# A two-layer pre-norm decoder on one core: second layers of the last feed-forward stage in another form for the second batch, two operations moved to GpSimd, and turns placed a chunk later

## The chip, the cores and the metric

The kernel runs on one core of a Trainium2 chip. The metric is the device time of one execution in microseconds: the median of three runs is 511.12 (511.1 to 512.3).

## What is computed

The input is x, 2 batches of 512 tokens of 128 features, and a context of 77 rows per batch. Six stages each add their result to x, and each reads a layer-normed x. The kernel calls them A, X, F, D, E and M. The reference, cut to the stages that the change touches:

```python
def _L0_ffn_ref(x, ...):            # stage F: one main network and the 2 best of 8 experts per batch
    main = gelu(x @ W1m + b1m) @ W2m + b2m
    ...
    h = gelu(einsum('bnd,bkdh->bknh', x, W1g) + b1g)
    eo = einsum('bknh,bkhd->bknd', h, W2g) + b2g
    return a * main + (1.0 - a) * einsum('bk,bknd->bnd', gate_w, eo)

def _L1_xattn_ref(...):             # stage E: attention over the 77 context rows, then a layer norm
    ...
    return normed * ln_gamma + ln_beta

def _L1_ffn_ref(x, ...):            # stage M: 8 experts for every token, gated by the 2 best of a router
    ...
    h = gelu(einsum('bsd,edh->bseh', x, w1) + b1)
    expert_out = einsum('bseh,ehd->bsed', h, w2) + b2
    sel = take_along_axis(expert_out, top_i[..., None], axis=2)
    return (top_p[..., None] * sel).sum(axis=2)

x = x + A(norm(x)); x = x + X(norm(x)); x = x + F(norm(x))
x = x + D(norm(x)); x = x + E(norm(x), ctx); x = x + M(norm(x))
```

## The kernel before

Everything is written out as one instruction list per engine, with semaphores between them. x[b] stays in on-chip memory as 128 partitions x 4 tiles x 128 features (512 tokens). A layer norm is four steps with names used in the lists: "stats" (VectorE bn_stats and bn_aggr, then GpSimd makes rstd, function norm), "hat" (VectorE, four tensor_scalar, line 880), "turnx" (the tensor engine turns the four tiles, line 1345, ScalarE copies the result to xT), and "split" (VectorE makes z_hi and z_lo, lines 888 and 890: a rounded fp32r copy and the rest).

The order around the change is written by hand in lists of items: F_ITEMS (line 94) for stage F, D_LATE for what is done between the heads of stage D, M_ITEMS (line 113) for stage M. Each engine runs through the same list and does its own part of each item, so an item's place in the list sets its place in each engine's queue.

**Feed-forward chunks.** A unit is one network (a main network or an expert) for one batch, with 4 chunks of 128 hidden units. "hidden" computes a chunk's hidden layer as 128 hidden units x 512 tokens with three fp32r matmuls (mm3, lines 1336 to 1340: high x high, high x low, low x high). ScalarE applies GELU and writes h_full (line 646), one of four buffers. "output" (line 1377) computes the second layer in fp32 with h_full's 128-token tiles as the stationary operand: four matmuls of 128 columns, giving token rows x features. Each fp32 matmul has two records in the trace. "chunk" n is hidden n+2 followed by output n. Hidden results go through two PSUM banks by turns.

**Stage F** has 6 units, 24 chunks: for each batch the main network and two experts, which SP loads once the gate of the batch is known (value_load of f_idx). Their first layers are split in high and low halves by GpSimd (f_split, lines 509 to 518), which also adds the row of biases to x; VectorE scales the second layers by the gate (f_split, line 937) and the bias. f_out adds the stage's result to x, and D's norm of that batch follows.

**Stage D** is 16 causal heads; stage E and M's router of the first batch are pieces placed between its heads, in the end GELUs too. Projections of a head (project) follow in the next head; that of the last head stands alone before stage M's pairs (line 1800).

**Stage M** has 16 units (8 experts, batch 0 then batch 1), 64 chunks, done in pairs of chunks (m_pair, line 1801: hidden n+2 and n+3, output n and n+1). E and the router of batch 1 are pieces placed one per pair (M_LATE, line 112). After the 4 chunks of a unit, VectorE adds the unit's result to x, times the token's gate (gate_unit, line 1310: four scalar_tensor_tensor with a scalar per partition). The gates of a batch are turned into gT for the bias product (M_gates, M_b2). At the end SP stores x[b].

At the end of E (e_ln_piece, line 975) VectorE normalises (e_on), multiplies with ln_gamma and adds to x.

## Time and profile before

| | us |
|---|---|
| median of the runs | 511.12 |
| the profiled execution's own time | 512.39 |
| its span, first to last instruction | 510.6 |
| tensor engine matmuls, busy | 487.3 (95%) |
| VectorE busy | 309.5 (61%) |
| ScalarE busy | 282.0 (55%) |
| GpSimd busy | 158.2 (31%) |
| mean granted clock | 1.000 |

Busy is the sum of an engine's instruction times, and matmuls overlap in it, so the tensor engine's share says how rarely it has nothing under way, not how fast it works. The start times in the timeline show the pace. In the text M's second batch is chunks 32 to 63, and "pair n" is the pair whose outputs are chunks n and n+1.

### The profile page before, as it was taken

The page shows a single profiled execution, that of the slowest core. Times are in us where ns is not written, and L with a number is a line of the kernel's source. Part 1 is how long each engine was busy: PE and PEld are TensorE (multiplying, and loading weights), DVE is VectorE, ACT ScalarE, POOL GpSimd, SP SyncE. Part 2 cuts the span into 40 slices and gives each one's busy share as a digit, 9 for nine tenths or more (in the row PEclk, how much of TensorE's full clock was granted, in tenths as well). Part 3 has the DMA queues.
Part 4 walks back from the last instruction along what each step waited for, and adds up shares of the span by engine and source line. Part 5 has one row for each costly group of instructions (what it writes and reads, how often), then busy time and mean ns, then how long its engine had stood idle before and what let it go on. Part 6 is the DMA issues. An engine that isn't in the chain of part 4 may idle for free.

```text
span 510.6 us, 8998 instructions
## 1 busy us (share of the span) xinstructions
PE 487.3 (95%) x3156; PEld 416.5 (82%) x3156; DVE 309.5 (61%) x877; ACT 282.0 (55%) x599; POOL 158.2 (31%) x226
## 2 busy tenths in 40 slices
PE   3999999999999999998899999999999999999997
PEld 2787888889888888787787787777767788999996
DVE  5367878777688787733536767686788323652111
ACT  1346676765566766556346555556455347474442
POOL 4225333433533436511532534445351010100000
PEclk9999999999999999999999999999999999999999
DMA  8900000000000021002600000000000000000000
GB/s 217 311 25 1 1 2 1 1 2 1 0 1 2 2 61 33 0 2 75 185 1 1 21 22 23 0 22 22 21 1 2 1 1 1 1 0 22 1 1 22
DMA packets 17586, 14.18 MB, mean 28 GB/s; under 512 B 2915, under 2 KB 14469, under 8 KB 17541
## 3 DMA queue, kind: packets, MB, share of 16 engines
q1 hardware_dynamic: 17541, 13.60, 9.8%
q8 instruction: 26, 0.43, 0.3%
q14 instruction: 19, 0.16, 0.1%
HBM read 13.07 MB, written 0.52 MB: 27 GB/s over the span
## 4 chain that ended last, share of the span: by engine, by line
PE 76%; DVE 12%; ACT 6%; issue 3%; POOL 2%; DMA 1%; DVEq 0%; ACTq 0%; POOLq 0%
PE psum L1334 66%; PE psum L1520 6%; DVE pT_lo L1119 3%; PE psum L1566 3%; DVE neg_max L1096 2%; ACT pT_hi L774 2%; PE psum L1345 1%; DVE xhat L880 1%; ACT h_full L646 1%; DVE bn L869 1%; ACT probs L765 1%; DVE x L1064 1%; POOL rstd L448 1%; DMA x<-x_dram 1%; ACT L646 1%
## 5 line engine op out<-in xcount | busy, mean ns | idle before, releaser
L765 ACT ACTIVATE probs<-psum,neg_max 128x592 f32<-128x592 f32 (+4 forms) x128 | 82.2, 643 | 84.6 <-DVE neg_max L1096 84.4
L1096 DVE TENSOR_REDUCE neg_max<-psum 128x1 f32<-128x592 f32 (+4 forms) x128 | 80.0, 627 | 39.3 <-PE psum L1334 38.0
L492 POOL TENSOR_SCALAR probs<-probs,rdenom 128x589 f32<-128x589 f32 x64 | 49.0, 765 | 93.3 <-DVE rdenom L1113 93.3
L1334 PE MATMUL psum<-k_hi,q_hi 128*128 128x296 f32 (+1 forms) x192 | 70.5, 367 | 2.2 <-ACT probs L765 1.9
L1119 DVE TENSOR_TENSOR pT_lo<-psum,pT_hi 128x512 fp32r<-128x512 f32 (+1 forms) x80 | 53.1, 681 | 25.9 <-ACT pT_hi L774 25.6
L646 ACT ACTIVATE h_full<-psum,M_b 128x512 f32<-128x512 f32 x64 | 43.7, 688 | 45.3 <-PE psum L1334 44.6
L1334 PEld LDWEIGHTS psum<-M_w,h_full 128*128 128x128 f32 x512 | 62.1, 192 | 2.7
L1334 PE MATMUL psum<-M_w,h_full 128*128 128x128 f32 x512 | 62.3, 275 | 0.0
L1334 PE MATMUL psum<-k_hi,q_lo 128*128 128x296 f32 (+1 forms) x192 | 58.6, 305 | 0.0
L1334 PE MATMUL psum<-k_lo,q_hi 128*128 128x296 f32 (+1 forms) x192 | 58.6, 305 | 0.0
L1334 PE MATMUL psum<-z_hi,w_hi 128*128 128x512 f32 x120 | 55.9, 466 | 0.9 <-ACT h_full L646 0.8
L774 ACT CAST pT_hi<-psum 128x512 fp32r<-128x512 f32 (+1 forms) x80 | 45.1, 585 | 9.5 <-PE psum L1520 9.5
L1334 PE MATMUL psum<-pT,values 128*128 128x128 f32 (+3 forms) x128 | 47.6, 454 | 0.3 <-DVE pT L1127 0.3
L1334 PE MATMUL psum<-z_hi,w_lo 128*128 128x512 f32 x120 | 47.3, 394 | 0.0
L1334 PE MATMUL psum<-z_lo,w_hi 128*128 128x512 f32 x120 | 47.3, 394 | 0.0
L1520 PE MATMUL psum<-consts,probs 128*128 128x128 f32 (+1 forms) x320 | 46.3, 274 | 1.0
L1520 PEld LDWEIGHTS psum<-consts,probs 128*128 128x128 f32 (+1 forms) x320 | 38.2, 142 | 9.7 <-DVE pT_lo L1119 2.4
L1318 DVE SCALAR_TENSOR_TENSOR x<-psum,gates,x 128x128 f32<-128x128 f32 x64 | 18.0, 343 | 41.2 <-PE psum L1334 41.1
L487 POOL TENSOR_TENSOR q_lo<-q_full,q_hi 128x512 fp32r<-128x512 f32 x16 | 20.4, 1274 | 72.7 <-ACT q_hi L780 72.7
L1334 PEld LDWEIGHTS psum<-k_hi,q_hi 128*128 128x128 f32 x192 | 36.3, 189 | 7.6 <-ACT probs L765 3.7
L1334 PEld LDWEIGHTS psum<-k_lo,q_hi 128*128 128x128 f32 x192 | 36.5, 190 | 2.5
L1334 PEld LDWEIGHTS psum<-k_hi,q_lo 128*128 128x128 f32 x192 | 36.2, 188 | 0.7
(240 smaller groups left out, 930.5 us busy)
## 6 DMA issues: line engine op xcount, KB each, us to landing
M_w<-M_w_dram SPq DMA_DIRECT2D x8, 256.0 KB, 2.8
F_W1e<-F_W1e_dram SPq DMA_DIRECT2D x4, 256.0 KB, 2.8
F_W2e<-F_W2e_dram SPq DMA_DIRECT2D x4, 256.0 KB, 3.1
x<-x_dram SPq DMA_DIRECT2D x2, 256.0 KB, 3.1
X_WqT<-X_WqT_dram SPq DMA_DIRECT2D x1, 512.0 KB, 7.5
X_WkT<-X_WkvT_dram SPq DMA_DIRECT2D x1, 512.0 KB, 8.8
X_WvT<-X_WkvT_dram SPq DMA_DIRECT2D x1, 512.0 KB, 5.6
X_Wo<-X_Wo_dram SPq DMA_DIRECT2D x1, 512.0 KB, 6.8
```

Source lines behind the costliest of these rows:

```text
L448: g.tensor_tensor(rstd[:, b], var_eps[:, b], minus_half[:], ALU.pow).then_inc(ln_rstd, 1)
L487: g.tensor_tensor(q_lo[p][:], q_full[p][:], q_hi[p][:], ALU.subtract).then_inc(q_ready, 1)
L492: g.tensor_scalar(probs[hd.p][:, i, 0:S + C], probs[hd.p][:, i, 0:S + C], rdenom[:, hd.p, i:i + 1], 1.0, ALU.mult, ALU.mult).then_inc(prob ...
L646: a.activation(h_full[g % 4][:], src, func, bias=bias).then_inc(h_gelu, 1)
L765: a.activation(dst, src, ACT.Exp, bias=neg_max[:, hd.p, i:i + 1], accum_out=sums[:, hd.p, i:i + 1]).then_inc(exp_done, 1)
L774: a.copy(pT_hi[k][0:n, :], bank[X_T[k % 2]][0:n, :]).then_inc(pT_hi_s, 1)
L1096: v.tensor_reduce(neg_max[:, hd.p, i:i + 1], scores, axes, ALU.max, negate=True).then_inc(max_ready, 1)
L1119: v.tensor_tensor(pT_lo[k][0:n, :], bank[X_T[k % 2]][0:n, :], pT_hi[k][0:n, :], ALU.subtract).then_inc(pT_lo_s, 1)
L1318: last = v.scalar_tensor_tensor(x[b][:, i, :], bank[M_Y[u % 2]][:, i * P:(i + 1) * P], gates[b][:, i, e:e + 1], x[b][:, i, :], ALU.mult, A ...
L1334: return nc.tensor.matmul(out, lhsT, rhs, start=start, stop=stop, skip_group_check=True)
L1520: return nc.tensor.transpose(bank[X_T[k % 2]][0:n, i * P:(i + 1) * P], probs[gh % 2][:, i, k * P:k * P + n], ident)
L1566: last = nc.tensor.transpose(bank[D_T[k % 2]][:, i * P:(i + 1) * P], probs[hd.p][:, i, c * P:(c + 1) * P], ident)
```

## The change

1. **Second layers of stage M, batch 1.** The second layer is computed the other way round: the weights are stationary and the hidden layer (512 tokens) moves, as three fp32r matmuls per chunk, giving features x tokens. For this GpSimd splits each expert's w2 in a high and a low half (w2_split, in the pair after the first batch used it); the high half of h is made by VectorE (even chunks) or ScalarE (odd chunks), the low half by VectorE. As tokens now lie along the columns, the gate is a row: gT goes to a DRAM tensor g_rows, and SP loads each expert's row of gates to all partitions (g_bc). VectorE multiplies a unit's result by it (columns_unit), GpSimd sums the products 0 to 6 in y_sum, and the sum and the last product are turned by the tensor engine (m_turn) and added to x (y_add). Batch 0 keeps its form (rows_unit).
2. **End of E.** The product with ln_gamma and the addition to x are done by GpSimd.
3. **Stage F.** F1's turn comes after chunk 5 instead of 4; the add of batch 0 (F_out) and D0's statistics come before F_split 1 1, which GpSimd now does after D0's hat, and the row of biases is an item of its own after it.
4. **Stage M's start.** The last head's projection is inside pair 2, after its hidden chunks; E's statistics of batch 1 come before pair 2 and every later piece of its chain one pair earlier.
5. Buffers of stage D are placed in one arena, so that the new tensors lie over them; some semaphores are merged.

```diff
 X_FILL = [[("hidden", 0)], [("hidden", 1)], [("chunk", 0)], [("chunk", 1)], [("chunk", 2)]]
 F_ITEMS = [
-    ("x_add", "X", 1), ("stats", "F", 1), ("chunk", 3), ("hat", "F", 1), ("chunk", 4), ("turnx", "F", 1),
-    ("chunk", 5), ("split", "F", 1), ("F_gate", 1), *chunks(6, 10), ("F_split", 1, 0), ("chunk", 10),
-    ("F_split", 1, 1), ("chunk", 11), ("F_out", 0), ("chunk", 12), ("stats", "D", 0), ("chunk", 13), ("hat", "D", 0),
-    ("chunk", 14), ("turnx", "D", 0), ("chunk", 15), ("split", "D", 0), ("chunk", 16), ("keys", "D", 0),
+    ("x_add", "X", 1), ("stats", "F", 1), ("chunk", 3), ("hat", "F", 1), ("chunk", 4), ("chunk", 5),
+    ("turnx", "F", 1), ("chunk", 6), ("split", "F", 1), ("F_gate", 1), *chunks(7, 10), ("F_split", 1, 0),
+    *chunks(10, 12), ("F_out", 0), ("stats", "D", 0), *chunks(12, 14), ("hat", "D", 0), ("F_split", 1, 1),
+    ("chunk", 14), ("turnx", "D", 0), ("chunk", 15), ("F_bias", 1), ("split", "D", 0), ("chunk", 16), ("keys", "D", 0),
     ("chunk", 17), ("values", 0), ("queries", 16), ("chunk", 18), ("chunk", 19), ("queries", 17), ("chunk", 20), ("chunk", 21),
     ("scores", 16, 0), ("chunk", 22), ("scores", 16, 1), ("chunk", 23), ("scores", 16, 2), ("scores", 16, 3)]
...
 M_PAIRS = range(2, B * NE * NM, 2)
-M_LATE = {2 * i: items for i, items in enumerate(late_chain(1), 1)}
-M_ITEMS = [("x_add", "D", 1), *late_d[15]]
+M_CHAIN_ITEMS = late_chain(1)
+M_LATE = {2 * i: items for i, items in enumerate(M_CHAIN_ITEMS[1:], 1)}
+Y_OUT = {B * NE * NM - 4: [("y_out", 0)]}
+M_ITEMS = [("x_add", "D", 1), *M_CHAIN_ITEMS[0], *late_d[15]]
 for n in M_PAIRS:
-    M_ITEMS += [("pair", n), *(late_d[16] if n == 2 else []), *M_LATE.get(n, [])]
+    M_ITEMS += [("pair", n), *(late_d[16] if n == 2 else []), *M_LATE.get(n, []), *Y_OUT.get(n, [])]
...
             for k, n in enumerate(("w1_hi", "w1_lo")))
+        free_slots = [PT_AT + i * KB2 for i in (1, 3, 5, 7, 8, 9)] + [VAL_AT + KB2, VAL_AT + 3 * KB2]
+        w2_hi = [at(f"w2_hi{e}", [P, NM, P], free_slots[e], F32R) for e in range(NE)]
+        w2_lo = [at(f"w2_lo{e}", [P, NM, P], XW_AT + e * KB2, F32R) for e in range(NE)]
+        h_hi = [at(f"h_hi{i}", [P, S], Q_AT + i * KB2, F32R) for i in range(4)]
+        h_lo = [at(f"h_lo{i}", [P, S], KEY_AT + i * SX * 4, F32R) for i in range(4)]
+        g_bc = [at(f"g_bc{i}", [P, S], PROB_AT + i * KB2) for i in range(4)]
+        y_sum = at("y_sum", [P, S], PROB_AT + prob_bytes)
...
+            sp.wait_ge(m_gT, 2)
+            sp.dma_start(t["g_rows"], gT[1][:]).then_inc(g_out, 16)
+            sp.wait_ge(g_out, 16)
+            for e in range(NE):
+                if e >= 4:
+                    sp.wait_ge(y_added, NE + e - 3)
+                load(g_bc[e % 4][:], t["g_rows"][e:e + 1].to_broadcast((P, S)), g_ld[e % 4])
+                if e == 3:
+                    sp.wait_ge(y_added, NE)
+                    store(0)
+            sp.wait_ge(x_added, 4)
+            store(1)
             sp.wait_ge(stored, 16 * B)
...
+                    if k:
+                        pool.wait_ge(ln_hat, ln_index("D", 0) + 1)
                 split_hi(F_W1e[b][k][:], k)
                 split_lo(F_W1e[b][k][:], k, 1 + 2 * b + k)
-                if k:
-                    pool.wait_ge(f_bias_s, 2 * b + 2)
-                    add_row(b, f_bias[:, b], "F")
+            def f_add_bias(b):
+                pool.wait_ge(f_bias_s, 2 * b + 2)
+                add_row(b, f_bias[:, b], "F")
             def m_split(n):
...
+            def w2_split(e):
+                pool.wait_ge(y_mm, F_CHUNKS + NM * (e + 1))
+                g.tensor_tensor(flat(w2_hi[e][:]), M_w2[:, e], const("ones", 1).to_broadcast((P, HID)),
+                                ALU.mult).then_inc(w2_hi_s, 1)
+                pool.wait_ge(w2_hi_s, e + 1)
+                g.tensor_tensor(flat(w2_lo[e][:]), M_w2[:, e], flat(w2_hi[e][:]), ALU.subtract).then_inc(w2_ready, 1)
+            def m_pair(n):
+                u = n // NM - 1
+                if n % NM:
+                    return
+                if u < NE:
+                    return w2_split(u)
+                e = u - NE
+                if not 1 <= e <= NE - 2:
+                    return
+                pool.wait_ge(y_added, u + 1)
+                if e > 1:
+                    pool.wait_ge(y_summed, e - 1)
+                g.tensor_tensor(y_sum[:], y_sum[:], y_part[e % 2][:], ALU.add).then_inc(y_summed, 1)
             def f_gate(b):
                 pool.wait_ge(ln_xT, ln_index("F", b) + 1)
...
                 add_row(b, row("ln_beta"), "E")
+            def e_ln_piece(b):
+                pool.wait_ge(e_norm, 5 * b + 5)
+                g.tensor_tensor(e_og[:], e_on[:], row("ln_gamma").unsqueeze(1).to_broadcast((P, NT, P)),
+                                ALU.mult).then_inc(e_scaled, 1)
+                pool.wait_ge(e_scaled, b + 1)
+                pool.wait_ge(x_written[b], W_E_BETA)
+                g.tensor_tensor(x[b][:], e_og[:], x[b][:], ALU.add).then_inc(x_written[b], 1)
             def x_bias():
...
             def m_gelu(n):
-                gelu(F_CHUNKS + n, bank[M_H[n % 2]], ACT.Gelu, M_b1[:, n % (NE * NM):n % (NE * NM) + 1])
+                act.wait_ge(h_mm, F_CHUNKS + n + 1)
+                if n < M_ROWS + 4:
+                    act.wait_ge(y_mm, F_CHUNKS + n - 3)
+                else:
+                    act.wait_ge(h_lo_s, n - 3 - M_ROWS)
+                a.activation(h_full[n % 4][:], bank[M_H[n % 2]], ACT.Gelu,
+                             bias=M_b1[:, n % (NE * NM):n % (NE * NM) + 1]).then_inc(h_gelu, 1)
+                if n >= M_ROWS and n % 2:
+                    act.wait_ge(h_gelu, F_CHUNKS + n + 1)
+                    act.wait_ge(y_mm, F_CHUNKS + n - 3)
+                    a.copy(h_hi[n % 4][:], h_full[n % 4][:]).then_inc(h_hi_act, 1)
...
                     last = v.tensor_scalar(e_on[:, i, :], bank[LATE_BANK[b]][:, i * P:(i + 1) * P], mv[:, b, i, 0:1],
                                            rstd[:, b, i:i + 1], ALU.subtract, ALU.mult)
                 last.then_inc(e_norm, 1)
-                dve.wait_ge(e_norm, 6 * b + 5)
-                v.tensor_tensor(e_og[:], e_on[:], row("ln_gamma").unsqueeze(1).to_broadcast((P, NT, P)),
-                                ALU.mult).then_inc(e_norm, 1)
-                dve.wait_ge(e_norm, 6 * b + 6)
-                dve.wait_ge(x_written[b], W_E_BETA)
-                v.tensor_tensor(x[b][:], e_og[:], x[b][:], ALU.add).then_inc(x_written[b], 1)
             done = [0]
...
+            def high_half(n):
+                dve.wait_ge(h_gelu, F_CHUNKS + n + 1)
+                dve.wait_ge(y_mm, F_CHUNKS + n - 3)
+                v.tensor_copy(h_hi[n % 4][:], h_full[n % 4][:]).then_inc(h_hi_dve, 1)
+            def low_half(n):
+                if n % 2:
+                    dve.wait_ge(h_hi_act, (n - M_ROWS) // 2 + 1)
+                    dve.wait_ge(y_mm, F_CHUNKS + n - 3)
+                else:
+                    dve.wait_ge(h_hi_dve, (n - M_ROWS) // 2 + 1)
+                v.tensor_tensor(h_lo[n % 4][:], h_full[n % 4][:], h_hi[n % 4][:], ALU.subtract).then_inc(h_lo_s, 1)
+            def halves(n):
+                if n % 2 == 0:
+                    high_half(n)
+                low_half(n)
             def d_scores(gh, j):
                 max_scores(gh, j)
...
-                                                  gates[b][:, i, e:e + 1], x[b][:, i, :], ALU.mult, ALU.add)
+                    last = v.scalar_tensor_tensor(x[0][:, i, :], tile_of(M_Y[u % 2], i), gates[0][:, i, u:u + 1],
+                                                  x[0][:, i, :], ALU.mult, ALU.add)
                 last.then_inc(y_added, 1)
-            def m_chunk(n):
-                if n % NM == 0 and n:
-                    gate_unit(n // NM - 1)
-            do["pair"] = m_chunk
+            def columns_unit(e):
+                dve.wait_ge(y_mm, F_CHUNKS + NM * (NE + e + 1))
+                dve.wait_ge(g_ld[e % 4], 16 * (e // 4 + 1))
+                dst = y_part[e % 2] if e else y_sum
+                if e >= 3:
+                    dve.wait_ge(y_summed, e - 2)
+                v.tensor_tensor(dst[:], bank[M_Y[e % 2]], g_bc[e % 4][:], ALU.mult).then_inc(y_added, 1)
+            def unit(u):
+                rows_unit(u) if u < NE else columns_unit(u - NE)
+            def m_pair(n):
+                if n % NM == 0:
+                    unit(n // NM - 1)
+                for m in range(max(n + 2, M_ROWS), min(n + 4, M_CHUNKS)):
+                    halves(m)
+            def y_add(part):
+                dve.wait_ge(y_turned, part + 1)
+                dve.wait_ge(x_added, part + 2)
+                v.tensor_tensor(x[1][:], tiled(bank[M_T[part]]), x[1][:], ALU.add).then_inc(x_added, 1)
+            do["pair"], do["y_out"] = m_pair, y_add
             follow(do, M_ITEMS)
-            gate_unit(B * NE - 1)
+            unit(B * NE - 1)
+            y_add(1)
...
                 u = n // NM
+                e, m, i, y = u % NE, n % NM, n % 4, bank[M_Y[u % 2]]
                 if n == 0:
                     pe.wait_ge(m_w2_ld, 16)
                 if n == NM:
-                    pe.wait_ge(b2_added, 1)
-                if n % NM == 0 and u >= 2:
+                    pe.wait_ge(x_added, 1)
+                if m == 0 and u >= 2:
                     pe.wait_ge(y_added, u - 1)
-                output(F_CHUNKS + n, M_w2[:, u % NE, (n % NM) * P:(n % NM + 1) * P], M_Y[u % 2], n % NM == 0,
-                       n % NM == NM - 1)
+                if u < NE:
+                    return output(F_CHUNKS + n, M_w2[:, e, m * P:(m + 1) * P], M_Y[u % 2], m == 0, m == NM - 1)
+                if m == 0:
+                    pe.wait_ge(w2_ready, e + 1)
+                pe.wait_ge(h_hi_act if n % 2 else h_hi_dve, (n - M_ROWS) // 2 + 1)
+                mm(y, w2_hi[e][:, m, :], h_hi[i][:], m == 0, False)
+                mm(y, w2_lo[e][:, m, :], h_hi[i][:], False, False)
+                pe.wait_ge(h_lo_s, n - M_ROWS + 1)
+                mm(y, w2_hi[e][:, m, :], h_lo[i][:], False, m == NM - 1).then_inc(y_mm, 1)
+            def m_turn(part):
+                if part:
+                    pe.wait_ge(y_added, B * NE)
+                else:
+                    pe.wait_ge(y_summed, NE - 2)
+                src = y_part[(NE - 1) % 2] if part else y_sum
+                for i in range(NT):
+                    last = nc.tensor.transpose(tile_of(M_T[part], i), src[:, i * P:(i + 1) * P], ident)
+                last.then_inc(y_turned, 1)
             def m_chunk(n):
...
                 d_weigh(gh, 3)
-            project(2 * HEADS - 1)
             def m_pair(n):
                 for m in range(n + 2, min(n + 4, M_CHUNKS)):
                     m_hidden(m)
+                if n == 2:
+                    project(2 * HEADS - 1)
                 m_output(n)
                 m_output(n + 1)
-            do["pair"] = m_pair
+            do["pair"], do["y_out"] = m_pair, m_turn
             follow(do, M_ITEMS)
+            m_turn(1)
...
```

The list of tensors gets g_rows, 8 x 512, internal to the device. The new h_hi, h_lo, g_bc, y_sum and y_part lie over buffers of stage D.

## Rows read from the trace of the kernel before

**Rows 1.** Stage table: us; PE PEld DVE ACT POOL busy; clock, DMA

```profile
470.00:480.00 10.00, 10.00 (x70) 9.11 (x69) 2.26 (x8) 4.13 (x6) 0.00 (x0) 1.00 0.00 0
```

**Rows 2.** Timeline of PE in M: start us, us, engine, line, operation

```profile
471.30 1.95 PE L1334 MATMUL psum<-M_w,h_full 128*128 128x128 f32 x16
473.01 0.48 PE L1334 MATMUL psum<-z_hi,w_hi 128*128 128x512 f32 x1
473.33 0.39 PE L1334 MATMUL psum<-z_lo,w_hi 128*128 128x512 f32 x1
...
474.49 1.95 PE L1334 MATMUL psum<-M_w,h_full 128*128 128x128 f32 x16
```

**Rows 3.** Timeline of PE, a hidden chunk straight after X's last fp32r weighing

```profile
225.77 0.40 PE L1334 MATMUL psum<-z_hi,w_hi 128*128 128x512 f32 x1
226.01 0.39 PE L1334 MATMUL psum<-z_lo,w_hi 128*128 128x512 f32 x1
```

**Rows 4.** By line: durations ns min/median/max, first and last start, forms

```profile
L888 DVE CAST z_hi<-xT x8: 415/422/631, 32.6 to 445.6; 128x512 fp32r<-128x512 f32 x8
L890 DVE TENSOR_TENSOR z_lo<-xT,z_hi x8: 691/693/1644, 33.1 to 446.1; 128x512 fp32r<-128x512 f32 x8
L780 ACT CAST q_hi<-q_full x16: 617/618/621, 260.7 to 378.8; 128x512 fp32r<-128x512 f32 x16
L646 ACT ACTIVATE h_full<-psum,M_b x64: 681/688/702, 393.2 to 503.2; 128x512 f32<-128x512 f32 x64
```

**Rows 5.** Groups of GpSimd by form: busy us, mean ns, idle before

```profile
L502 POOL TENSOR_TENSOR w_lo<-M_w,w_hi 128x512 fp32r<-128x512 f32 x8 | 10.5, 1308 | 0.1
L496 POOL TENSOR_TENSOR w_hi<-M_w,consts 128x512 fp32r<-128x512 f32 x8 | 8.3, 1043 | 0.0
```

**Rows 6.** Timeline of the start, where VectorE and GpSimd overlap

```profile
6.56 1.11 DVE L880 TENSOR_SCALAR xhat<-x,mv,rstd 128x128 f32<-128x128 f32 x4 [0.34 <-POOL rstd L448]
7.93 2.06 DVE L880 TENSOR_SCALAR xhat<-x,mv,rstd 128x128 f32<-128x128 f32 x4 [0.26 <-POOL rstd L448]
8.64 1.27 POOL L453 TENSOR_TENSOR x<-x,rows 128x512 f32<-128x512 f32 x1 [0.74 <-DMA rows<-rows_dram]
10.07 1.26 POOL L453 TENSOR_TENSOR x<-x,rows 128x512 f32<-128x512 f32 x1 [0.16 <-DVE xhat L880]
10.09 1.33 DVE L1191 COPY a_mask<-consts 128x128 f32<-128x128 f32 x1
```

**Rows 7.** Timeline of stage F, the chains to the turns of F1 and D0

```profile
228.46 0.69 DVE L1052 TENSOR_TENSOR x<-psum,x 128x512 f32<-128x512 f32 x1 [4.86 <-PE psum L1334]
233.06 0.66 PE L1345 MATMUL psum<-consts,xhat 128*128 128x128 f32 x4 [1.47 <-DVE xhat L880]
243.50 1.38 DVE L940 SCALAR_TENSOR_TENSOR f_bias<-F_b2e,f_g,f_bias 128x128 f32<-128x128 f32 x1
245.84 0.68 DVE L950 TENSOR_TENSOR x<-psum,x 128x512 f32<-128x512 f32 x1
248.17 1.28 POOL L453 TENSOR_TENSOR x<-x,f_bias 128x512 f32<-128x512 f32 x1
252.03 0.66 PE L1345 MATMUL psum<-consts,xhat 128*128 128x128 f32 x4 [1.77 <-DVE xhat L880]
```

**Rows 8.** Timeline of PE between D and M: the last projection

```profile
399.57 1.16 PE L1334 MATMUL psum<-D_Wo,uT 128*128 128x128 f32 x8 [0.68 <-ACT uT L795]
```

**Rows 9.** Timeline of VectorE, the last gated adds

```profile
506.82 1.13 DVE L1318 SCALAR_TENSOR_TENSOR x<-psum,gates,x 128x128 f32<-128x128 f32 x4 [3.83 <-PE psum L1334]
```

**Rows 10.** Timeline of PE in head 28, scores that waited for ScalarE

```profile
371.16 0.33 PE L1334 MATMUL psum<-k_hi,q_hi 128*128 128x128 f32 x1 [0.21 <-ACT probs L765]
```

**Rows 11.** Timeline of M: E's rstd of batch 1, and M1's turn

```profile
434.92 0.20 POOL L544 TENSOR_TENSOR rstd<-rstd,e_rsum 128x4 f32<-128x4 f32 x1
444.38 0.60 PE L1345 MATMUL psum<-consts,xhat 128*128 128x128 f32 x4
```

**Rows 12.** DMA issues: count, KB each, median us to landing

```profile
M_w<-M_w_dram SPq DMA_DIRECT2D x8, 256.0 KB, 2.8
```

122 lines of the change are left out of this document (66 added, 56 removed).

## The prediction

> **What bounds the kernel now.** First come the waits of the tensor engine and the stage table, then the timeline. In the second feed-forward stage the tensor engine is busy all of every ten microseconds at the full granted clock, while VectorE works 2.26, ScalarE 4.13 and GpSimd nothing [rows 1]. What counts there is how closely matmuls start behind each other. The timeline shows the pattern of a pair of chunks [rows 2]: six fp32r matmuls of 512 columns (two hidden chunks) and then 16 records of fp32 matmuls of 128 columns (the second layers of two chunks). A pair takes 474.49 - 471.30 = 3.19 us. The 16 records take 473.01 - 471.30 = 1.71; the first fp32r matmul after them takes 473.33 - 473.01 = 0.32; the other five take (474.49 - 473.33) / 5 = 0.232 each. Elsewhere the kernel waits in few places, which the edits touch: the turn of F1 idles 1.47 and that of D0 1.77 in the first feed-forward stage [rows 7], and the last projection idles 0.68 [rows 8].
>
> **Second layers of the second batch (saves 4.6).** Each chunk's four fp32 matmuls (eight records) become three fp32r matmuls of 512 columns with the weights stationary. Where a hidden chunk follows fp32r matmuls of another product, its first matmul takes 226.01 - 225.77 = 0.24 [rows 3], so the 0.32 at the switch goes too. A pair is then 12 x 0.232 = 2.78, 0.40 less. Of the 14 pairs from chunk 32 to 58 two still follow fp32 transposes or bias matmuls and gain 0.32: 12 x 0.40 + 2 x 0.32 = 5.4. The last four chunks save 4 x (0.855 - 0.696) = 0.6 and the switch 0.1.
>
> Does the rest keep up with 2.78? VectorE does for each pair one cast (0.42), two subtractions (0.69 each) [rows 4] and half a product with the gates (half of 0.68, as the add at 245.84 [rows 7]): 2.15. ScalarE does two GELUs (0.69 each) and one cast (0.62): 2.0 [rows 4]. By order of time: the GELU of the first hidden chunk of a pair ends some 1.6 after the pair starts, the second at 2.3, its cast at 2.9, its low half at 3.6. The output that reads it comes at 2.78 + 1.39 + 0.70 + 0.46 = 5.3, so there are 1.7 us of cover; if that went, each microsecond beyond would be paid in each of 15 pairs. The hidden bank is free at 1.6, needed at 2.78. GpSimd's adds of y_sum (six, about the 1.29 of a subtraction [rows 5]) come every second pair.
>
> The gates' rows: once ScalarE has copied gT, a 16 KB store and a broadcast load of 256 KB follow. A load of 256 KB lands after 2.8 [rows 12]; with as much for the store it is 5.6. The first product is two pairs and the bias matmuls away (about 6.5), and a further 1.7 would be hidden by the cover above. Cost 0, bounds 0 to 2. SP issues these when its expert loads are long done, and only its own stores are queued behind.
>
> The end is longer. Now: last matmul, four gated adds, store; the adds start at 506.82 and take 1.13 [rows 9]. Then: one product (0.68), four transposes (0.66) and one add (0.68), all as in [rows 7], and two more handoffs of 0.04: 2.1, that is +1.0. The first turn, of y_sum, stands ahead of the last two chunks: four fp32 records of 0.107 (1.71 / 16), 0.43, with the 0.1 of a switch; GpSimd's last sum is ready about 2.9 after the pair starts, the pair ends at 2.78: +0.1. Together -5.4 - 0.7 + 1.0 + 0.6 = -4.5.
>
> **Turns a chunk later in the first feed-forward stage (saves 2.5).** Chunk 5 goes ahead of F1's turn. The turn is at 233.06 after 1.47 of idle, a chunk costs half a pair, 1.59, so the turn stays where it is and one chunk is done before it. That alone gives nothing if D0's turn stays at 252.03. Its chain starts with the add at 245.84. F1's chain, from add (228.46) to turn (233.06), took 4.60; D0's took 252.03 - 245.84 = 6.19, since GpSimd had the split of the last expert and the bias row (248.17, 1.28) ahead of its norm [rows 7]. Both are now behind the norm. The add now precedes the scaling of the second expert: it waits for chunk 11, done 1.47 earlier, and for VectorE, which ends the first expert's bias at 243.50 + 1.38 = 244.88 [rows 7]. So the turn is at 244.9 + 4.6 = 249.5, 2.5 earlier. Tensor work of the chunks ahead ends near 248.6, so about 0.9 of idle stays. Bounds: 0 (the turn stays at 252.03) to 3.2 (both idles gone). Late next: the last expert's split starts only after the norm's hat, 249.4, and takes 1.04 + 1.31 [rows 5], ready at 251.8; it is needed by chunk 20's hidden layer, over 5 us later. VectorE's keys of D0 come after it, up to 1 us later relative to the turn than before, with one chunk between; I count 0, bounds 0 to +1.
>
> **Last projection inside pair 2 (saves 0.7).** The 0.68 of waiting for uT [rows 8] is filled with two hidden chunks (1.48). Bounds 0 to 0.8. The residual of batch 1 comes some 2.5 later relative to the pairs, while its chain starts one pair (3.19) earlier in the list.
>
> **Scale and sum at the end of E by GpSimd (saves 0.2).** VectorE loses two operations of about 0.68 (the add at 245.84 [rows 7] has their size); in head 28 the engine behind it made the tensor engine wait 0.21 [rows 10]. GpSimd needs about 1.29 each. M's statistics of batch 0 follow in the middle of that head, and VectorE stands before them until GpSimd is done, with score reductions and the causal head's adds queued behind; what is ahead of them (a reduction, a query, a copy, a reduction) covers that. Bounds -0.2 to +1.3.
>
> **Collisions on the second batch's chain (costs 1.0).** GpSimd now splits w2 in every second pair of the first batch: eight times 1.04 + 1.31 [rows 5]. VectorE's hat tiles, 1.11 alone, took 2.06 when a GpSimd add overlapped them, 0.95 more, and its copy at 10.09 ended with the GpSimd operation that started at 10.07 [rows 6]; the longest z_lo was 1.64 against 0.69 [rows 4]. Two hats stand directly behind a GpSimd norm that is followed by such a split: E1 and M1. E1: pair 2's hidden chunks and the projection take 2.5; then VectorE adds the residual (1.13, as the gated adds of [rows 9]), copies a column, and statistics, norm and hat take 4.60 - 0.69 = 3.9, so the hat ends at 7.8 after the pair's start; the turn comes after the outputs (1.7), the bias (eight records, 0.9) and pair 4 (3.2), at 8.3: slack 0.5. M1: in the trace rstd of E is done at 435.12 and M1's turn is at 444.38 [rows 11]; in the new order a split of w2 (2.35) and E's two operations (2.6) follow on GpSimd, to 440.1, and 3.9 more make 444.0: slack 0.4. One blocked tile in each costs 0.95 - 0.5 and 0.95 - 0.4: 1.0. The lower bound is 0; the upper, both operations of the split ahead of each hat as that copy was, is 2 x 2.35 - 0.9 = 3.8. The Trainium skill, "SBUF — State Buffer", section "SBUF: two separate sides", says that VectorE and GpSimd take a shared pair of ports exclusively for a whole instruction, and the loser fully blocks. The trace agrees with its 2.06. Taken at its word for both halves of each split, it would give that upper bound where I take 1.0.
>
> **The sum.** -4.5 - 2.5 - 0.7 - 0.2 + 1.0 = -6.9. The profiled execution took 512.39 around a span of 510.6, so it would be 505.5. The runs' median is 511.12, 1.27 below the profiled one; the same difference gives 504.2.
>
> **Rivals.**
> (a) The first stage does not move: D0's turn stays bound by a chain, now by VectorE's shared work. For it: VectorE and GpSimd are both busy from 243.5 to 249.5 [rows 7]. Against it: GpSimd's 1.59 of extra queue is simply gone. 504.2 + 2.5 = 506.7.
> (b) The second layers of batch two are bound by making the halves, and a pair stays at 3.19. For it: VectorE's 2.15 becomes 2.8 if every second subtraction takes the 1.64 of [rows 4]. Against it: the cover of 1.7. The 6.1 of the pairs are lost, the longer end stays: 504.2 + 6.1 = 510.3, no change.
> (c) Slower: GpSimd's splits hold up VectorE's part of the second batch's chain at each of the five places where the tensor engine stands directly behind it (turns of E1 and M1, e_p, gates, first product with gates), each by a whole split: 5 x 2.35 = 11.8 instead of 1.0. It decides from the point where a place has under 0.7 of slack. For it: [rows 6], and the gates are just in time now. Against it: at three of the five no split is due in those pairs. 504.2 + 10.8 = 515.0.
>
> **Chances.** Forecast 0.77, (a) 0.09, (b) 0.07, (c) 0.06, else 0.01. Within 0.3% (1.5 us) a measurement of this kernel can't be told from no change. Faster: forecast and (a), 0.87; same: (b), 0.07; slower: (c), 0.06. Of the forecast's own bounds the collisions (+2.8), the gates (+2) and the halves push up, and the first stage (-0.7) and the collisions (-1.0) down: 502.3 to 507.8, which takes in (a).
>
> **What would show it.** A pair of the second batch at 2.8 instead of 3.19, with three 512-column matmuls per chunk. D0's turn 2 to 3 us earlier. No wait for uT before the last projection. The turns of E1 and M1 with idle before them, ended by xhat, and xhat rows over 334 ns. Between the last matmul of chunk 63 and the store about 2.1 us. A wait on h_lo or h_hi in the second batch would make the second term wrong; an idle of over 1 us ahead of the first product would make the gates' cost wrong.

## The result, and the profile after

The changed kernel takes 508.96 us (median of 6 runs, 508.3 to 509.9); the kernel before took 512.28 beside it (6 runs). The ratio is 0.9937, 95% interval 0.9922 to 0.9951: faster, but only by 0.6%, or 3.3 us, where 6.9 was forecast, and outside the range of 502.3 to 507.8. Of the 4.8 us between the forecast 504.2 and 508.96, 1.2 stand in the kernel before, whose median was 511.12 when the forecast was made and 512.28 beside the change. Executions of the kernel before differ: those with a clock on record took 510.7 to 512.1 where its mean was 0.999 or 1.000 (one 513.5) and 513.0 to 515.9 where it was 0.993 to 0.997, so a microsecond or two between a kernel and the kernel before says little on its own. The profiled execution took 509.89 around a span of 508.0, so the span is 2.6 shorter than before.

Laid on the trace of before at fixed points, most of the gain is there and then goes in one stretch. Measured from the start, the turn of D0 comes 3.3 us earlier, pair 4 of stage M 5.2 earlier (400.20 against 405.36), but pair 36, in which the second batch's second layers are under way, 1.3 us later (464.76 against 463.45). So 6.5 us are lost between about 400 and 465, although the first two pairs in the new form already gain 0.7 there. The 12 pairs behind it gain 4.8, and the longer end gives back 0.9: -5.2 + 6.5 - 4.8 + 0.9 = -2.6.

What worked comes first. This is the timeline of TensorE in the second batch, to be read against [rows 2]:

```profile
475.88 0.40 PE L1445 MATMUL psum<-z_hi,w_hi 128*128 128x512 f32 x1
...
477.74 0.39 PE L1445 MATMUL psum<-h_lo,w_hi 128*128 128x512 f32 x1
...
478.67 0.40 PE L1445 MATMUL psum<-z_hi,w_hi 128*128 128x512 f32 x1
```

A pair takes 478.67 - 475.88 = 2.79 instead of 3.19. The turn of D0, to be read against the last line of [rows 7]:

```profile
248.69 0.66 PE L1456 MATMUL psum<-consts,xhat 128*128 128x128 f32 x4 [0.44 <-DVE xhat L959]
```

It was at 252.03. The two traces already differ by 0.5 at the start of this stage (a hidden chunk at 227.66 against 228.18), so the change gives 2.8. The last projection (399.57 after a wait of 0.68 in [rows 8]) is at 396.34 without a wait.

What did not work shows in the stage table of the changed kernel (columns as in [rows 1], against which the last line is to be read):

```profile
430.00:440.00 10.00, 7.30 (x53) 6.59 (x51) 6.90 (x16) 2.75 (x4) 8.27 (x9) 1.00 0.00 0
440.00:450.00 10.00, 9.85 (x59) 9.08 (x60) 2.81 (x10) 4.71 (x7) 0.28 (x2) 0.83 0.01 2
450.00:460.00 10.00, 8.55 (x57) 7.43 (x56) 9.18 (x35) 9.11 (x13) 4.46 (x4) 1.00 0.01 2
470.00:480.00 10.00, 10.00 (x45) 8.13 (x44) 9.22 (x13) 6.92 (x11) 2.58 (x2) 1.00 0.16 55
```

TensorE works 7.30 of the ten microseconds from 430, and in the next ten its mean granted clock is 0.83. The idle times, from TensorE's timeline:

```profile
404.45 0.66 PE L1456 MATMUL psum<-consts,xhat 128*128 128x128 f32 x4 [0.80 <-DVE xhat L959]
440.15 0.66 PE L1456 MATMUL psum<-consts,xhat 128*128 128x128 f32 x4 [2.86 <-DVE xhat L959]
457.45 0.60 PE L1545 MATMUL psum<-consts,gates 128*8 128x128 f32 x4 [1.45 <-DVE gates L1116]
```

These are the turns of E1 and M1 and the transposes of the gates. Behind the first stand VectorE and GpSimd at 401, behind the second at 435 (L959 is the hat, L570 and L573 are the two operations of a split of w2, L616 the sum at the end of E):

```profile
401.41 1.04 POOL L570 TENSOR_TENSOR w_hi<-M_w,consts 128x512 fp32r<-128x512 f32 x1
401.48 2.92 DVE L959 TENSOR_SCALAR xhat<-x,mv,rstd 128x128 f32<-128x128 f32 x4 [0.48 <-POOL rstd L482]
402.53 1.27 POOL L573 TENSOR_TENSOR w_lo<-M_w,w_hi 128x512 fp32r<-128x512 f32 x1
...
431.35 1.28 POOL L616 TENSOR_TENSOR x<-e_og,x 128x512 f32<-128x512 f32 x1
...
434.03 0.19 POOL L480 TENSOR_SCALAR var_eps<-mv 128x4 f32<-128x4 f32 x1 [1.41 <-DVE mv L952]
434.31 1.02 POOL L482 TENSOR_TENSOR rstd<-var_eps,minus_half 128x4 f32<-128x4 f32 x1
435.30 1.04 POOL L570 TENSOR_TENSOR w_hi<-M_w,consts 128x512 fp32r<-128x512 f32 x1
435.36 4.74 DVE L959 TENSOR_SCALAR xhat<-x,mv,rstd 128x128 f32<-128x128 f32 x4 [0.41 <-POOL rstd L482]
436.42 1.26 POOL L573 TENSOR_TENSOR w_lo<-M_w,w_hi 128x512 fp32r<-128x512 f32 x1
437.64 1.04 POOL L570 TENSOR_TENSOR w_hi<-M_w,consts 128x512 fp32r<-128x512 f32 x1
438.76 1.26 POOL L573 TENSOR_TENSOR w_lo<-M_w,w_hi 128x512 fp32r<-128x512 f32 x1
```

The four tiles of a hat, 1.11 alone [rows 6], take 2.92 beside two operations of GpSimd and 4.74 beside four. In the second case GpSimd runs the splits of experts 4 and 5 one straight after the other. Expert 4's had been free since about 431, but in GpSimd's list it stands behind M1's norm. This norm was late: it waited 1.41 us for VectorE's statistics, and these for the sum that GpSimd ended at 432.6. By the time that split was done, unit 5's chunks had freed expert 5's w2 as well. The view of the hat's line in that stretch (durations in ns, shortest, median and longest) shows how it goes:

```profile
L959 DVE TENSOR_SCALAR xhat<-x,mv,rstd x4: 1059/1246/1422, 435.4 to 438.7; 128x128 f32<-128x128 f32 x4
```

Every tile of 0.34 us lasts about as long as one GpSimd operation (1.04 or 1.26): four tiles beside four operations, the engines taking turns.

### The profile page after: what moved, and what is told of

It reads as the page before. It is cut to its first block, busy times and chain, and to the rows that moved or that the text cites. A ratio compares the mean times of both kernels' runs of the same rounds, so it can differ in the third digit from the quotient of the medians.

```text
span 508.0 us, 8822 instructions
## 1 busy us (share of the span) xinstructions
PE 483.1 (95%) x3004; PEld 407.5 (80%) x3004; DVE 347.3 (68%) x899; ACT 291.6 (57%) x615; POOL 189.3 (37%) x252
## 4 chain that ended last, share of the span: by engine, by line
PE 73%; DVE 15%; ACT 4%; issue 3%; POOL 2%; DMA 1%; SPq 0%; ACTq 0%; DVEq 0%; POOLq 0%
PE psum L1445 63%; PE psum L1630 6%; PE psum L1676 3%; DVE pT_lo L1192 3%; DVE xhat L959 2%; DVE neg_max L1169 2%; ACT pT_hi L853 1%; PE psum L1456 1%; DVE bn L948 1%; DVE x L1137 1%; POOL rstd L482 1%; ACT probs L844 1%; DMA F_b2e<-F_b2e_dram 1%; DMA x<-x_dram 1%; ACT h_full L736 1%
## 5 line engine op out<-in xcount | busy, mean ns | idle before, releaser
L1445 PEld LDWEIGHTS psum<-M_w,h_full 128*128 128x128 f32 x256 | 32.3, 198 | 1.5
L1445 PE MATMUL psum<-M_w,h_full 128*128 128x128 f32 x256 | 32.4, 280 | 0.0
L1445 PEld LDWEIGHTS psum<-z_hi,w_hi 128*128 128x128 f32 x120 | 22.7, 189 | 9.8 <-ACT probs L844 4.6
```

The lines of the kernel that those rows point to most:

```text
L1445: return nc.tensor.matmul(out, lhsT, rhs, start=start, stop=stop, skip_group_check=True)
```

## The experiments

The theory was: GpSimd's splits of w2 stand beside the hats and the gates' chain, each GpSimd operation holds one VectorE instruction, and the idle time behind M1's hat also costs clock. The rivals: the second batch's chain is late by itself (it starts a pair earlier, and GpSimd has E's end to do), or the gain of the new second layers is smaller than the pair suggests.

The kernels were measured in three groups, each beside the kernel before: guard_hats, guard_all, w2_act_dve and rows_both (the kernel before 513.68), then e_end1_vector, f_order_alone, late_m1_4 and w2_late67 (511.99), then w2_behind_gates, w2_act_dve again, projection_alone and e_end_vector (513.84). The changed kernel was in none of them. Where its 508.96 is set against an experiment, the difference of the medians can be off by a microsecond or more, as the kernel before's own medians are. The ratios to the kernel before, and the two traces between the same pairs, stand beside it.

**guard_hats: the splits wait for the hats.**

```diff
             def w2_split(e):
+                if e == 0:
+                    pool.wait_ge(ln_hat, ln_index("E", 1) + 1)
+                if e == 4:
+                    pool.wait_ge(ln_hat, ln_index("M", 1) + 1)
                 pool.wait_ge(y_mm, F_CHUNKS + NM * (e + 1))
```

> The changed kernel with two waits more on GpSimd: the split of w2 for expert 0 waits for E1's rows to be normalised (hat), that of expert 4 for M1's. Theory (GpSimd's splits hold VectorE, and the long idle time of TensorE behind M1's hat brings the granted clock down): the four tiles of E1's hat take 1.1 us instead of 2.92 and those of M1's 1.1 instead of 4.74; TensorE's idle time before the turns of E1 (0.80) and M1 (2.86) goes, and the granted clock of 440 to 450 us is 1.00 instead of 0.83 (another 1.6). 0.80 + 2.86 + 1.6 = 5.3 off the 508.96 of the changed kernel: 503.7. Rival (the second batch's chain is late by itself, since it starts a pair earlier and GpSimd also scales and sums E's end): the hats get short, but TensorE still stands over 1.5 us before M1's turn, and the time is 507 or more.

Measured: 504.2 (503.7 to 506.4; ratio 0.9821, interval 0.9788 to 0.9854). From its trace, the hat's line around M1 and around E1, GpSimd and the stage table:

```profile
L963 DVE TENSOR_SCALAR xhat<-x,mv,rstd x4: 337/342/347, 434.0 to 434.8; 128x128 f32<-128x128 f32 x4
L963 DVE TENSOR_SCALAR xhat<-x,mv,rstd x4: 339/340/346, 401.2 to 401.9; 128x128 f32<-128x128 f32 x4
435.19 1.04 POOL L574 TENSOR_TENSOR w_hi<-M_w,consts 128x512 fp32r<-128x512 f32 x1 [1.23 <-DVE xhat L963]
440.00:450.00 10.00, 9.96 (x70) 8.99 (x69) 5.88 (x33) 8.70 (x11) 2.82 (x3) 1.00 0.01 2
```

The tiles are back at 0.34 us, TensorE has no idle time before either turn, and the granted clock is 1.00. The same work, the same engines, two waits more, 4.8 us less by the medians. The ratios' intervals do not touch, and between the starts of pairs 4 and 36 the trace has 58.84 us instead of 64.56, 5.7 less. The rival of a chain late by itself falls for E1 and M1.

**guard_all: the gates too.** The names m_rl, m_s and m_og below are tiny steps (4 to 32 columns) of VectorE's chain that makes the gates.

```diff
+                if e == 6:
+                    pool.wait_ge(m_chain, M_CHAIN + M_CHAIN_D)
+                if e == 7:
+                    pool.wait_ge(m_gates, 2)
```

> guard_hats with two waits more: the split of expert 6 waits for the language probabilities' chain (m_d), that of expert 7 for the second batch's gates. Theory: the steps m_rl and m_og, which took 1.14 and 1.03 us beside GpSimd, take what they took before, and TensorE's idle time before the gates' transposes falls from 1.45 to about 0.3: 1.15 under guard_hats, 502.5. Rival (the gates are late because VectorE has more of its own work there): under 0.4 between the two kernels, and the idle time stays above 1.0.

Measured: 504.14 (503.9 to 504.8), no gain over guard_hats; the 1.15 expected did not come. Its trace:

```profile
448.59 0.79 DVE L1115 TENSOR_SCALAR m_s<-m_e 128x4 f32<-128x4 f32 x1 [0.46 <-ACT m_e L772]
...
450.98 0.60 PE L1553 MATMUL psum<-consts,gates 128*8 128x128 f32 x4 [0.71 <-DVE gates L1124]
451.30 3.11 DVE L1371 TENSOR_TENSOR h_lo<-h_full,h_hi 128x512 fp32r<-128x512 f32 x2
454.46 0.51 PE L1453 MATMUL psum<-h_lo,w_hi 128*128 128x512 f32 x1 [0.34 <-DVE h_lo L1371]
```

The idle time at the gates halves (0.71 instead of 1.45), but the splits only move: expert 6's now stands beside m_s, and expert 7's beside the first two low halves, which take 3.11 instead of 1.29, so that the column product waits 0.34. VectorE is busy 9.56 of the ten microseconds from 450, held time included. Here the guards chose another victim and did not remove one.

**w2_act_dve: the halves of w2 by ScalarE and VectorE.**

```diff
 # ScalarE, after the GELUs of pair 4u+4
+                    a.copy(flat(w2_hi[u][:]), M_w2[:, u]).then_inc(w2_hi_s, 1)
 # VectorE, after unit u's sum
+                        v.tensor_tensor(flat(w2_lo[u][:]), M_w2[:, u], flat(w2_hi[u][:]),
+                                        ALU.subtract).then_inc(w2_ready, 1)
 # GpSimd
-                    return w2_split(u)
+                    return
```

> The changed kernel with the halves of w2 made by ScalarE (copy) and VectorE (subtract) behind each unit's sum; GpSimd splits nothing in this stage. Theory: no GpSimd instruction stands beside the hats and the gates, so both hats take 1.1 us; E's end starts 2.3 us earlier on GpSimd; the price is 0.69 of VectorE's time per unit, behind the unit's sum (0.69 x 1 in the gates' path at most). Time 502 to 503, clock 1.00 in 440 to 450. Rival (the load of the chain's engines counts, whoever carries it): TensorE still stands 1.5 us or more before the turns of E1, M1 and the gates together, time 505 or more.

Measured: 503.11 (501.9 to 503.3; ratio 0.9778, interval 0.9750 to 0.9806), and 502.89 when it was run again. From 400 to 470 TensorE waits 0.59 at the gates and 0.27 at 419, and nowhere else; the clock is 1.00 throughout. Eight splits that cost GpSimd 8 x 2.35 cost the two other engines 8 x (0.62 + 0.69), and none of it is on the path but some of that 0.59.

**rows_both: the first part of the change undone.**

```diff
-                if u < NE:
+                if u < 2 * NE:
                     return output(F_CHUNKS + n, M_w2[:, e, m * P:(m + 1) * P], M_Y[u % 2], ...)
 # and: no splits, no halves, no loads of gates; gated adds and stores as before in both batches
```

> The changed kernel with its first part undone: second layers of both batches as fp32 products by rows, no splits of w2, no loads of gates, the end as before; stage F's order, E's end on GpSimd and the last projection in pair 2 stay. Theory: the hats are short (1.1 us each), no clock fall, so 5.5 to 6.5 come back, and the 4.8 us of the twelve shorter pairs less the 0.9 of the longer end are given up: 508.96 - 6.5 + 3.9 = 506.4 (505.8 to 507.4), that is, faster than the changed kernel, the first part being a loss as it stands. Rival (parts 2 and 4 make the chain late): 508.96 + 3.9 = 512.9, with TensorE standing over 2 us before M1's turn.

Measured: 506.78 (506.4 to 507.7; ratio 0.9859, interval 0.9831 to 0.9888): 2.2 faster than the changed kernel, whose interval ends at 0.9922. Its hats take 1.12, TensorE has no idle time at E1, M1 or the gates. So the first part of the change, as it was written, costs more than it brings. In one group of measurements, the same part brings 506.78 - 503.11 = 3.7 once its splits do not run on GpSimd. The idle time at the gates is gone here as well, with the sum of unit 6 in the same place among the gates' steps, so VectorE's own work there is not its cause.

**e_end1_vector and e_end_vector: E's scale and sum back on VectorE,** in the second batch, and in both.

```diff
             def e_ln_piece(b):          # GpSimd
+                if b:                   # e_end_vector: if True
+                    return
 # VectorE, after e_on, for b == 1 (e_end_vector: both)
+                v.tensor_tensor(e_og[:], e_on[:], row("ln_gamma")..., ALU.mult)
+                v.tensor_tensor(x[b][:], e_og[:], x[b][:], ALU.add)
```

> The changed kernel with scale and sum at the end of E of the second batch back on VectorE (the first batch's stay on GpSimd); GpSimd's splits stay unguarded. Theory (M1's hat took 4.74 us because GpSimd, 2.4 us late from E's end, ran the splits of experts 4 and 5 back to back): GpSimd now has at most one split beside M1's hat, so the hat takes about 2.9 us, TensorE's idle time before M1's turn falls from 2.86 to under 0.5 and the granted clock of 440 to 450 us stays 1.00: 508.96 - 2.86 - 1.6 = 504.5 (503.8 to 505.8). Rival (one split beside the hat is enough, or the splits themselves hold up VectorE's product and sum as much): the idle time stays over 1.5 us, 507 or more.

> The changed kernel with scale and sum at the end of E back on VectorE in both batches. Theory: as e_end1_vector (504.9), and the 0.8 us that the first batch's move gained in D's head 28 are given back: 505.7. Rival (the move in the first batch gained nothing by itself): 504.9, and head 28 no longer than in e_end1_vector.

Measured: 504.92 (504.2 to 506.2) and 505.78 (505.2 to 507.1). M1's hat in e_end1_vector:

```profile
435.16 1.04 POOL L570 TENSOR_TENSOR w_hi<-M_w,consts 128x512 fp32r<-128x512 f32 x1
435.23 2.92 DVE L961 TENSOR_SCALAR xhat<-x,mv,rstd 128x128 f32<-128x128 f32 x4 [0.40 <-POOL rstd L482]
436.28 1.27 POOL L573 TENSOR_TENSOR w_lo<-M_w,w_hi 128x512 fp32r<-128x512 f32 x1
...
438.20 0.66 PE L1466 MATMUL psum<-consts,xhat 128*128 128x128 f32 x4
...
438.40 1.04 POOL L570 TENSOR_TENSOR w_hi<-M_w,consts 128x512 fp32r<-128x512 f32 x1 [0.85 <-PE psum L1455]
```

With 2.4 us less on GpSimd the hat starts 6.31 after VectorE's e_on (E's normalised rows), and not 7.45 as in the changed kernel. So there is one split beside it and not two: it takes 2.92, which the chain's slack just covers, and the turn at 438.20 has no wait. The next split finds its w2 freed only at 438.40. That is the second half of the cause: a split became a pile of two because another part of the change had made the chain late. E_end_vector gives back 0.86 by the medians of two groups, which alone would not show it (the ratios are 0.9846 and 0.9840), but also in the traces: pair 4 starts at 402.09 and not at 401.23, and the difference arises in D's head 28. VectorE's add, for which the next projection waits, starts at 370.97 there and at 370.12 in e_end1_vector; the row of waits that the prediction read, 0.21 at the scores [rows 10], was only the smaller sign of the same queue.

**late_m1_4: idle time without a collision.**

```diff
+            def norm_late(stage, b):    # GpSimd, on top of w2_act_dve
+                if stage == "M":
+                    for k in range(4):
+                        g.tensor_tensor(e_og[:], e_on[:], row("ln_gamma")..., ALU.mult)
+                norm(stage, b)
```

> w2_act_dve (no splits on GpSimd) with M1's reciprocal deviation held back on GpSimd by four products that it repeats (E's scaled rows, 1.17 us each with the gap, 4.7 together), while VectorE waits and nothing stands beside it. M1's hat ended 1.2 us ahead of its turn there, so TensorE stands 3.4 us. Theory (idle time of TensorE of about 3 us itself brings the granted clock down): the hat stays at 1.1 us, the clock of the 10 us behind the turn is about 0.83, and the time is 503.1 + 3.4 + 1.6 = 508.1. Rival (the clock fell for some other reason than this idle time): clock 1.00 there, 506.5.

Measured: 507.96 (507.5 to 509.2), against 503.0 for w2_act_dve: 5.0 more by the medians of two groups, for 3.58 of idle time. The turn and the two slices around it:

```profile
430.00:440.00 10.00, 6.42 (x45) 5.81 (x44) 4.56 (x20) 3.25 (x5) 6.57 (x7) 0.91 0.00 0
439.58 1.12 PE L1474 MATMUL psum<-consts,xhat 128*128 128x128 f32 x4 [3.58 <-DVE xhat L972]
440.00:450.00 10.00, 10.00 (x57) 9.16 (x56) 2.84 (x9) 4.91 (x7) 0.00 (x0) 0.75 0.01 2
```

Idle time alone brings the clock down here, with no split on GpSimd beside the hat. By the medians the fall costs 4.96 - 3.58 = 1.4. The trace is of the slowest of the four executions (509.17), and there it costs 2.7: from the start of pair 22 to that of pair 26 it has 13.96 us, w2_act_dve 7.68, and 3.58 of the 6.28 are idle.

**f_order_alone and projection_alone: two other parts by themselves, on the kernel before.**

```diff
 # f_order_alone: F_ITEMS, the split of the second expert behind D0's hat, the bias row later
-    ("x_add", "X", 1), ("stats", "F", 1), ("chunk", 3), ("hat", "F", 1), ("chunk", 4), ("turnx", "F", 1),
+    ("x_add", "X", 1), ("stats", "F", 1), ("chunk", 3), ("hat", "F", 1), ("chunk", 4), ("chunk", 5),
...
 # projection_alone
+                if n == 2:
+                    project(2 * HEADS - 1)
-M_ITEMS = [("x_add", "D", 1), *late_d[15]]
+M_ITEMS = [("x_add", "D", 1), *M_CHAIN_ITEMS[0], *late_d[15]]
```

> The kernel before with stage F's part of the change alone (F1's and D0's rows turned a chunk later, the second expert's split and the bias later on GpSimd). Theory: the turn of D0 comes 2.8 us earlier as in the changed kernel, nothing behind it takes it back: 512.28 - 2.8 = 509.5, a ratio of 0.9945. Rival (the step only works since other parts follow it): 511.5 or more.

> The kernel before with the last projection of D in pair 2 and the second batch's chain a pair earlier, nothing else. Theory: the 0.68 us for which TensorE waited for the weighted values ahead of this projection go (0.7 to 0.9), and without splits on GpSimd an earlier chain collides with nothing: 512.0 - 0.8 = 511.2, ratio 0.998. Rival (the earlier chain itself costs time, at E1's or M1's turn): TensorE stands at one of these, 512.5 or more.

Measured: f_order_alone 509.16 against 511.99 beside it, 2.8 less (ratio 0.9928, interval 0.9905 to 0.9950). Its trace gives the turn of D0 less than that:

```profile
249.24 0.66 PE L1348 MATMUL psum<-consts,xhat 128*128 128x128 f32 x4 [1.35 <-DVE xhat L883]
```

It is 2.8 earlier than in the kernel before, but 0.9 of this is there before the stage (the hidden chunk at 227.29 against 228.18), so the new order gives 1.9 in this execution. The chain to D0's turn starts behind a load of the second batch's experts. VectorE's first scaling of their second layers, released by that load, starts 14.84 after that hidden chunk, where it is 13.92 in the changed kernel; the 0.92 between them is the difference of the idle times at the turn, 1.35 and 0.44.

Projection_alone took 512.99 against 513.84, 0.85 less, but the interval, 0.9960 to 1.0008, takes in no change. Its trace has the projection at 399.77 without a wait, 152.31 us instead of 153.33 from D0's turn to pair 4, and no idle time at the turns of E1 and M1: the earlier chain alone hurts nothing. The size stands on the trace and not on the times.

**w2_late67 and w2_behind_gates: towards a better version.**

```diff
 # experts whose w2 is split, by pair
-SPLITS: 4: 0, 8: 1, 12: 2, 16: 3, 20: 4, 24: 5, 28: 6, 32: 7     (w2_act_dve)
+SPLITS: 4: 0, 8: 1, 12: 2, 16: 3, 20: 4, 24: 5, 36: 6, 40: 7     (w2_late67)
+SPLITS: 4: 0, 8: 1, 12: 2, 16: 3, 20: 4, 24: 5, 30: 6, 32: 7     (w2_behind_gates)
```

> w2_act_dve with the halves of w2 of experts 6 and 7 made in pairs 36 and 40 instead of 28 and 32, behind the gates. Theory: ScalarE's copy of 0.6 us stood ahead of the exponential that the gates wait for, and the last 0.59 us of TensorE's idle time at the gates goes: 503.11 - 0.6 = 502.5. Rival (VectorE's own chain of the gates is the limit): the idle time stays 0.4 or more, 503.0.

Measured: 503.93 (503.5 to 504.8), not faster. The idle time at the gates is gone, as expected, but two pairs of the second batch lengthen:

```profile
459.93 0.40 PE L1453 MATMUL psum<-z_hi,w_hi 128*128 128x512 f32 x1
...
461.72 0.51 PE L1453 MATMUL psum<-h_hi,w_hi 128*128 128x512 f32 x1 [0.23 <-DVE h_hi L1359]
463.49 0.40 PE L1453 MATMUL psum<-z_hi,w_hi 128*128 128x512 f32 x1
```

This one takes 3.56 and so does the one from 466.26, 0.78 too much each. VectorE is near its limit there: w2_act_dve, without these subtracts, has it at 8.74 of the ten microseconds from 460 and 9.38 of those from 470.

> w2_act_dve with the halves of w2 of experts 6 and 7 made in pairs 30 and 32: expert 6's behind the gates and behind the halves of chunks 32 and 33 (on ScalarE behind the exponential and the GELUs), expert 7's as in w2_act_dve. Theory: the exponential of the gates comes 0.6 us earlier, so TensorE's idle time at the gates (0.59) goes as in w2_late67, and the two pairs of the second batch that took 3.56 us there instead of 2.78 take 2.78 again, since VectorE's two subtracts stand ahead of that stretch: 0.6 under w2_act_dve, about 502.5. Rival (VectorE is as full between the gates and the first column product): a pair between 32 and 40 takes over 3.3, no gain over w2_act_dve.

> w2_act_dve once more, beside w2_behind_gates on the same chip: theory 503.1, that is 0.6 over w2_behind_gates; rival: no difference between the two.

Measured side by side: 502.68 (501.5 to 503.4, ratio 0.9779, interval 0.9748 to 0.9810) and 502.89 (501.8 to 503.8). The wait at the gates is gone, but the pair from 454.87 takes 3.18 where it takes 2.87 in w2_act_dve, and the difference is within the spread. Both beat the changed kernel by about 6 us. Which of the two is faster stays open.

## Why the prediction was wrong

By its own steps:

- **Second layers of the second batch, 4.5: right.** Twelve pairs took 33.31 instead of 38.13, 4.8 as counted, and the two before them gained 0.7; the end is 0.9 longer, as counted; the gates' rows were in time. By rows_both and w2_act_dve the part is worth 3.7, the idle 0.59 at the gates in the latter included. Its halves never made TensorE wait in the changed kernel.
- **Turns in stage F, 2.5: right,** 2.8 by the traces of before and after; alone 2.8 by the medians and 1.9 in the one trace. How much of D0's idle time stays (0.9 was forecast, 0.44 and 1.35 were measured) moves with the landing of a load, of which the prediction says nothing.
- **Last projection, 0.7: right** in direction and size on the trace (0.9 from the last heads to pair 4).
- **E's end on GpSimd, 0.2: under-sized,** 0.8 in D's head 28 for the first batch. For the second batch it had a cost of its own, which the prediction only used to place GpSimd in time and never charged.
- **Collisions, +1.0: the step that failed.** The term was mis-sized. It cost about 6 by the medians, the changed kernel's 508.96 against 503.0 with the splits elsewhere, and 6.7 in the profiled execution: idle times of 0.80, 2.86 and 1.45, and 1.6 of clock. The mechanism was named, and E1 and M1 were named as its places. The size was wrong in four ways. (1) One blocked tile was charged per hat, where each operation of GpSimd blocks one: two at E1 (1.8 more in the hat, 0.80 of idle time), four at M1 (3.6 more, 2.86 of idle time). The slack, the hat's growth less the idle time, was even larger than counted, 1.0 and 0.8 instead of 0.5 and 0.4. (2) GpSimd was put at one split in its place in the list. Its splits wait for a unit's chunks, and as it was late it found the next wait satisfied too, so the two splits ran as one block. (3) The gates were taken as free of splits. Those of experts 6 and 7 stand there and hold m_rl and m_og, 1.8 together, and TensorE's idle time is 1.45. It is gone in rows_both and in w2_late67, where GpSimd splits nothing; the 0.59 that stays in w2_act_dve goes once expert 6's halves are made behind the gates (w2_behind_gates). (4) The idle time took clock with it: the row below, the second layers of the next pair behind the idle time, took 3.00 instead of the 1.95 of [rows 2]. The idle times at E1 and M1, 3.66 together, still lie under the upper bound of 3.8; what goes beyond it are the gates and the clock, (3) and (4).

```profile
442.58 3.00 PE L1445 MATMUL psum<-M_w,h_full 128*128 128x128 f32 x16
```

Some of the prediction's own sums were off as well. The ends of its range do not follow from its bounds: 504.2 + 2.8 for the collisions + 2 for the gates' rows would be 509.0, and not 507.8. In rival (b), VectorE's 2.15 with one of its two subtractions at 1.64 is 3.1, and not 2.8.

The slices at 0.83 and 0.75 are means over the engine's two levels, 1.2 and 2.4 GHz; what the engine did before each fall was to stand idle for 2.86 and 3.58 us. Two of the changed kernel's six executions had a mean clock of 1.000 over the whole span and took 508.3, four had 0.994 to 0.995 and took 508.8 to 509.9, so the fall seems to cost 0.5 to 1.6 and not to come every time. Only one of the four has a trace, so what the two at 1.000 did at M1's turn is not shown.

The Trainium skill, "SBUF — State Buffer", section "SBUF: two separate sides", which the prediction weighed, says of the port pair that VectorE and GpSimd share: "whichever ... starts first gets the pair for the whole instruction; the other fully blocks". The traces agree, with tiles of 1.06 to 1.42 beside operations of 1.04 and 1.26, and 0.34 without them. The prediction's upper bound of 3.8 would have put the kernel at 504.2 + 2.8 = 507.0, and still left out the gates and the clock.

Of the rivals, (b) fell: a pair is 2.8, and no half was late. (a) fell: D0's turn moved. (c) had the right mechanism at three of its five places, with prices of 0.8, 2.9 and 1.45 rather than 2.35 each, and no stall by a split at e_p (E's attention weights) or at the first product. With 6 us of it, the other parts still made the kernel faster. The chance of 0.06 was given to all five at once; that two or three places stall was given none.

## What to carry to other kernels

Before work is put on GpSimd "since it is idle", list VectorE's short operations on the path and what GpSimd can be doing at each, counted as one held instruction for every GpSimd operation that may stand there; where GpSimd's work waits only for data, allow for a late engine that runs all of it in one block. A wait on the critical operation (here on the hat, as the same change has it for the expert's split in stage F) cost nothing at E1 and M1, and gave 4.8 of the 6 us. At the gates, where VectorE was nearly full, it only picked another victim, and giving the work to ScalarE and VectorE was better by about 1 us. Price the parts of a change against each other, not only one by one: here, at M1's turn, E's end on GpSimd (w2_act_dve) and the splits on GpSimd (e_end1_vector) caused no idle time apart, and 2.9 us together.

## What the runs showed of the hardware

Where VectorE and GpSimd contended, neither starved: they took turns instruction by instruction, so four tiles of 0.34 against four operations took 4.74, and beside these short tiles GpSimd's own operations kept their lengths (1.04 and 1.26). Beside long VectorE operations GpSimd was held too: in guard_all its second half of a split took 1.62 beside the low halves of h. VectorE's tiny operations are held as well: m_rl on 16 columns took 1.14 and m_og on 32 columns 1.03, instead of 0.17 and 0.19. Its gated sums from PSUM were not held: 1.13 beside a split in e_end1_vector, as in [rows 9].

Idle times of 0.80 and 1.45 us (E1's turn, the gates) left the granted clock at 1.00 in their slices, and so did the 1.77 of [rows 7] in the kernel before; 2.86 and 3.58 were followed by 0.83 and 0.75. In the last stretch, the cast of a high half took 1.51 instead of 0.43 each of the six times that GpSimd's sum of y ran beside it. No pair there is longer for it, and the last of them stands in the timeline of the end:

```profile
499.63 1.29 POOL L588 TENSOR_TENSOR y_sum<-y_sum,y_part 128x512 f32<-128x512 f32 x1 [4.24 <-DVE y_part L1420]
499.69 1.51 DVE L1355 CAST h_hi<-h_full 128x512 fp32r<-128x512 f32 x1
...
503.20 0.69 DVE L1420 TENSOR_TENSOR y_part<-psum,g_bc 128x512 f32<-128x512 f32 x1
503.95 0.66 PE L1899 MATMUL psum<-consts,y_part 128*128 128x128 f32 x4 [0.78 <-DVE y_part L1420]
504.64 0.69 DVE L1434 TENSOR_TENSOR x<-psum,x 128x512 f32<-128x512 f32 x1 [0.75 <-PE psum L1899]
```

From the product at 503.20 to the end of the last add it is 2.13, the 2.1 of the prediction, against the 1.13 of [rows 9].
